# Sigmoids by tanh, inverse roots by GpSimd's power and gates as token products, in a fused recurrent-attention kernel

### What does this kernel compute?

```python
xn = (x - mean) / sqrt(var + 1e-5)
# attention, per head h
q, k, v = xn @ Wq.T, xn @ Wk.T, xn @ Wv.T
g = sigmoid(xn @ Wg.T + bg)                  # one gate per token and head
q = q * rsqrt(mean(q * q) + 1e-6) * qk_gain
k = k * rsqrt(mean(k * k) + 1e-6)
y_in = softmax(mask(q @ k.T / sqrt(128))) @ v   # inside each chunk of 64
kv = k.T @ v                                    # per chunk
gamma = exp(sum(log(g)))                        # over the chunk's tokens
state = state * gamma + kv                      # from chunk to chunk
s = (y_in + q @ state) @ Wo.T
# feed-forward
r = sigmoid(xr @ W_r.T); k = xk @ W_k.T        # xr, xk: mixes of xn and xn shifted by a token
f = r * (square(relu(k)) @ W_v.T)
out = x + s * (f * sigmoid(f))
```

### What was edited?

- Sigmoids: sigmoid(a) = (1 + tanh(a/2))/2. ScalarE computes a tanh and VectorE multiplies (tanh + 1) by the other factor in one instruction; the factor of a half goes into the scale of the square. The additions of one and the reciprocals of 512 columns are gone.
- Inverse roots: GpSimd adds epsilon and raises to the power -0.5 (`ALU.pow`), for the layer norm (128x4) and the row roots (128x16). ScalarE's Ln and Exp for them are gone. The squares of the next tile wait for the roots of the one before.
- Gates: the logits come as rows, a 32-partition group for each tile, through four matmuls at different column groups of TensorE. ScalarE takes one Exp, VectorE adds one, takes the reciprocal of 128 columns and multiplies over the tokens of a chunk; the products are put on a diagonal and spread by the matmul with ones.
- Moves: `y` goes from VectorE to GpSimd; `relu` from ScalarE to VectorE, and the square behind it to the next tile; the statistics ahead of `sg`; `ffn` behind the softmax of its tile; the layer norm's scaling is split around the softmax's Exp.
- ScalarE's table set is `exp_and_others` in place of `natural_log_exp_and_others`.

```diff
@@ -392,13 +390,14 @@
             def z_stage(s, par):
                 pe.wait_ge(xhi_ready, s + 1)
                 for j in range(NT):
-                    last = pe.matmul(MI[:, j * H:(j + 1) * H], xT[par][:, 1 + j * P:1 + (j + 1) * P],
-                                     small_wT[:, 3 * D:3 * D + H], start=True, stop=True)
+                    last = pe.matmul(MI[j * GR:(j + 1) * GR, 0:P], small_wT[:, 3 * D:3 * D + GR],
+                                     xT[par][:, 1 + j * P:1 + (j + 1) * P], start=True, stop=True,
+                                     tile_position=(0, j * GR))
                 last.then_inc(z_filled, 1)
 
             def gate_stage(s):
-                pe.wait_ge(logg_ready, s + 1)
-                pe.matmul(MI[:, 0:3 * NT * H], all_ones[:, :], log_g[:, :, :, :].rearrange("p k j h -> p (k j h)"),
+                pe.wait_ge(gdiag_ready, s + 1)
+                pe.matmul(MI[:, 0:3 * NT * H], all_ones[:, :], g_diag[:, :, :, :].rearrange("p k j h -> p (k j h)"),
                           start=True, stop=True).then_inc(gates_filled, 1)
...
-            def norm_stage(s):
-                act.wait_ge(var_ready, s + 1)
-                act.activation(ln_var[:, :], mean_var[:, :, 1], ACT.Ln, bias=eps[:, 0:1]).then_inc(lnvar_done, 1)
-                act.wait_ge(lnvar_done, s + 1)
-                act.activation(rstd[:, :], ln_var[:, :], ACT.Exp, scale=-0.5).then_inc(rstd_ready, 1)
-
...
-            def gate_log_stage(s):
-                act.wait_ge(zneg_ready, s + 1)
-                act.activation(z_l1p[:, :, :], z_neg[:, :, :], ACT.Exp).then_inc(zexp_done, 1)
-                act.wait_ge(zexp_done, s + 1)
-                act.activation(z_l1p[:, :, :], z_l1p[:, :, :], ACT.Ln, bias=1.0).then_inc(zl1p_ready, 1)
+            def gate_exp_stage(s):
+                act.wait_ge(z_filled, s + 1)
+                if s == 0:
+                    act.wait_ge(small_ready, 2)
+                need(act, gprod_ready, s * 2)
+                act.activation(z_exp[:, :], MI[:, 0:P], ACT.Exp, bias=bg_neg[:, 0:1], scale=-1.0).then_inc(zexp_ready, 1)
 
             def decay_stage(s, par):
                 act.wait_ge(gates_filled, s + 1)
                 n = NT * H
-                act.activation(q_decay[par][:, :, :, 1], MI[:, 0:n].rearrange("p (j h) -> p j h", j=NT), ACT.Exp)
-                act.activation(decay[par][:, 0, :, :].rearrange("p j h -> p (j h)"), MI[:, n:2 * n], ACT.Exp)
-                act.activation(decay[par][0:CH, 1, :, :].rearrange("p j h -> p (j h)"), MI[0:CH, 2 * n:3 * n],
-                               ACT.Exp).then_inc(decay_ready, 1)
+                act.activation(q_decay[par][:, :, :, 1], MI[:, 0:n].rearrange("p (j h) -> p j h", j=NT), ACT.Copy)
+                act.activation(decay[par][:, 0, :, :].rearrange("p j h -> p (j h)"), MI[:, 2 * n:3 * n], ACT.Copy)
+                act.activation(decay[par][0:CH, 1, :, :].rearrange("p j h -> p (j h)"), MI[0:CH, n:2 * n],
+                               ACT.Copy).then_inc(decay_ready, 1)
 
             def r_stage(s):
                 act.wait_ge(r_filled, s + 1)
-                need(act, rone_done, s)
-                act.activation(r_exp[:, :], MI[:, :], ACT.Exp, scale=-1.0).then_inc(rexp_ready, 1)
+                need(act, ffn_ready, s)
+                act.activation(r_tanh[:, :], MI[:, :], ACT.Tanh, scale=0.5).then_inc(rtanh_ready, 1)
 
             def k_stage(s):
-                act.wait_ge(k_filled, s + 1)
-                act.activation(k_relu[:, :], MI[:, :], ACT.Relu).then_inc(krelu_ready, 1)
                 act.wait_ge(krelu_ready, s + 1)
                 need(act, v_filled, s)
-                act.activation(k_act[:, :], k_relu[:, :], ACT.Square).then_inc(kact_ready, 1)
+                act.activation(k_act[:, :], k_relu[:, :], ACT.Square, scale=0.5).then_inc(kact_ready, 1)
 
             def f_stage(s):
                 act.wait_ge(ffn_ready, s + 1)
-                act.activation(f_exp[:, :], ffn[:, :], ACT.Exp, scale=-1.0).then_inc(fexp_ready, 1)
+                act.activation(f_tanh[:, :], ffn[:, :], ACT.Tanh).then_inc(ftanh_ready, 1)
...
-            def squares(b, first_job, k, dst=squared):
+            def squares(b, first_job, k, tiles_done, dst=squared):
                 act.wait_ge(proj_filled, first_job + k + 1)
+                need(act, rms_ready, tiles_done)
                 for i in range(HB):
                     last = act.activation(dst[:, k * HB + i, 0:D], PJ[k % 2][:, i * D:(i + 1) * D], ACT.Square,
                                           accum_out=ssq[b][:, k * HB + i:k * HB + i + 1])
                 last.then_inc(proj_read, 1)
 
-            def rms_stage(b, first_job, count):
-                act.wait_ge(proj_read, first_job + 4)
-                act.activation(ln_ms[:, :], ssq[b][:, :], ACT.Ln, bias=eps[:, 1:2], scale=1.0 / DK)\
-                    .then_inc(lnms_done, 1)
-                act.wait_ge(lnms_done, count)
-                act.activation(rms[b][:, :], ln_ms[:, :], ACT.Exp, scale=-0.5).then_inc(rms_ready, 1)
-
...
@@ -753,27 +738,25 @@
                     nxt = not (last_s and j == NT - 1)
                     nb = (j + 1) % 2
                     if nxt:
-                        squares(nb, job(s, j, 0), 0)
+                        squares(nb, job(s, j, 0), 0, g)
                     if g > 0:
                         attT_stage(nb, g - 1)
+                    if j == 1:
+                        k_stage(s)
                     if nxt:
-                        squares(nb, job(s, j, 0), 1)
+                        squares(nb, job(s, j, 0), 1, g)
                     if j < NT - 1:
                         v_hi_stage(s, j)
                     elif not last_s:
                         xn_hi_stage(s + 1, 1 - par)
                     if nxt:
-                        squares(nb, job(s, j, 0), 2)
-                    if j == 0 and not last_s:
-                        norm_stage(s + 1)
+                        squares(nb, job(s, j, 0), 2, g)
                     if j == 2 and not last_s:
                         mix_stage(s + 1, 1 - par)
                     if nxt:
-                        squares(nb, job(s, j, 0), 3)
+                        squares(nb, job(s, j, 0), 3, g)
                     if j == 2 and not last_s:
-                        gate_log_stage(s + 1)
-                    if nxt:
-                        rms_stage(nb, job(s, j, 0), g + 2)
+                        gate_exp_stage(s + 1)
                     makes_p = j >= 2 and not last_s
                     if j == 0:
                         r_stage(s)
@@ -785,17 +768,17 @@
                         factorsT_stage(nb, g + 2)
                     if makes_p:
                         p_stage(s + 1, 1 - par, p_heads(j, 1), job(s, j, p_at(1)))
+                    if j == 0 and not last_s:
+                        xn_stage(s + 1, 1 - par, (0, 1))
                     if j in V_BEFORE_EXP and nxt:
                         v_stage(nb, job(s, j, v_at(s, j)), 0, g)
                     if j == 0:
                         factorsT_stage(nb, g + 2)
-                        if not last_s:
-                            xn_stage(s + 1, 1 - par)
                     act.wait_ge(shifted_ready, g + 1)
                     act.activation(own[j % 2][:, :, :], own[j % 2][:, :, :], ACT.Exp, scale=SCALE)\
                         .then_inc(exp_ready, 1)
-                    if j == 0:
-                        k_stage(s)
+                    if j == 0 and not last_s:
+                        xn_stage(s + 1, 1 - par, (2, 3))
                     if nxt:
                         for i in range(1 if j in V_BEFORE_EXP else 0, 2):
                             v_stage(nb, job(s, j, v_at(s, j)), i, g)
...
-            def z_stage(s):
-                dve.wait_ge(z_filled, s + 1)
-                dve.tensor_tensor(zb[:, :, :], MI[:, 0:NT * H].rearrange("p (j h) -> p j h", j=NT),
-                                  bg_all[:, :].rearrange("p (o h) -> p o h", o=1).broadcast_to([P, NT, H]), ALU.add)\
-                    .then_inc(zb_done, 1)
-                dve.wait_ge(zb_done, s + 1)
-                dve.scalar_tensor_tensor(z_neg[:, :, :], zb[:, :, :], -1.0, zb[:, :, :], ALU.mult, ALU.min)\
-                    .then_inc(zneg_ready, 1)
-
             def gate_stage(s):
-                dve.wait_ge(zl1p_ready, s + 1)
-                for kind, rows in ((0, slice(0, CH)), (1, slice(0, P)), (2, slice(CH, P))):
-                    last = dve.scalar_tensor_tensor(log_g[rows, kind, :, :], zb[rows, :, :], 0.0, z_l1p[rows, :, :],
-                                                    ALU.min, ALU.subtract)
-                last.then_inc(logg_ready, 1)
-
-            HALF = T // 2
-
-            def r_stage(s, half):
-                dve.wait_ge(rone_done, s + 1)
-                t = slice(half * HALF, (half + 1) * HALF)
-                dve.reciprocal(r_sig[:, t], r_sig[:, t]).then_inc(rsig_done, 1)
+                dve.wait_ge(zexp_ready, s + 1)
```

(185 more changed lines are left out.)

### Where does the old version spend its time?

The page is one execution under the profiler, slowest core; times in us unless marked ns, Lnnn a source line. Parts: engine busy times, 40 slices in busy tenths (PEclk is TensorE's granted clock), DMA queues, the critical chain, the costliest instruction groups (busy, mean ns, idle before and its releaser), DMA issues.

```text
span 969.6 us, 17944 instructions
## 1 busy us (share of the span) xinstructions
PE 916.9 (95%) x5820; PEld 777.4 (80%) x5820; DVE 863.8 (89%) x1378; ACT 741.1 (76%) x3105; POOL 602.6 (62%) x511
## 2 busy tenths in 40 slices
PE   6899999999999999999999999999999999999996
PEld 5588787888888788787887888888887887878885
DVE  5798998989989898998989989899898989989896
ACT  5777878788787877778788787887878778787771
POOL 1485666757567485665757567485674856567583
PEclk9999999999999999999999999999999999999998
DMA  4212313213222222313213222122313213122131
GB/s 117 101 54 88 121 45 121 89 45 121 88 78 88 89 77 88 114 53 110 98 46 120 67 98 88 64 102 88 109 56 110 75 69 121 48 107 88 45 110 55
DMA packets 41004, 83.67 MB, mean 86 GB/s; under 512 B 3528, under 2 KB 32592, under 8 KB 32720
## 3 DMA queue, kind: packets, MB, share of 16 engines
q1 hardware_dynamic: 40912, 82.53, 24.1%
HBM read 77.80 MB, written 4.72 MB: 85 GB/s over the span
## 4 chain that ended last, share of the span: by engine, by line
PE 55%; DVE 27%; ACT 11%; issue 4%; POOL 2%; DMA 1%; POOLq 0%; ACTq 0%; DVEq 0%
PE PJ L429 25%; PE OUT L472 9%; PE SC L573 7%; PE OUT L480 6%; DVE r_sig L871 5%; PE SC L460 5%; ACT vp L715 3%; POOL att L1147 2%; ACT xn L631 2%; DVE p_q L968 2%; DVE own L1010 2%; DVE total L1017 2%; DVE woT L920 2%; ACT wqk_in L701 2%; DVE own L998 1%
## 5 line engine op out<-in xcount | busy, mean ns | idle before, releaser
L701 ACT ACTIVATE wqk_in<-PJ 128x128 f32<-128x128 f32 x1008 | 266.1, 293 | 13.4 <-PE PJ L429 11.9
L701 ACT ACTIVATION_READ_ACCUMULATOR wqk_in<-PJ 128x1 f32 x1008 | 225.8, 225 | 0.0
L1147 POOL TENSOR_TENSOR att<-own,inv_total 64x512 f32<-64x512 f32 x64 | 94.9, 1483 | 184.6 <-DVE inv_total L1019 184.6
L429 PE MATMUL PJ<-w_hi,xT_hi 128*128 128x512 f32 x384 | 180.2, 469 | 13.9 <-ACT vp L715 12.9
L429 PE MATMUL PJ<-w_lo,xT_hi 128*128 128x512 f32 x384 | 151.7, 395 | 0.0
L429 PE MATMUL PJ<-w_hi,xT_lo 128*128 128x512 f32 x384 | 151.6, 395 | 0.0
L1114 POOL TENSOR_TENSOR wo_in<-p_q,q_decay 128x512 f32<-128x512 f32 x96 | 123.2, 1301 | 32.7 <-DVE p_q L968 32.7
L1125 POOL TENSOR_TENSOR v_lo<-wv_in,v_hi 128x512 fp32r<-128x512 f32 x96 | 123.5, 1307 | 18.8 <-ACT v_hi L653 18.8
L1104 POOL TENSOR_TENSOR wv_in<-vp,v_scale 128x512 f32<-128x512 f32 x96 | 125.3, 1324 | 11.1 <-ACT vp L715 7.4
L968 DVE TENSOR_TENSOR p_q<-p_raw,factors 128x512 f32<-128x512 f32 x128 | 117.7, 960 | 15.9 <-DMA factors<-factors_hbm 13.0
L472 PEld LDWEIGHTS OUT<-vp,attT 128*128 128x128 f32 x1024 | 125.2, 193 | 6.6 <-DVE sg L1052 1.2
(11 more groups left out here) (155 smaller groups left out, 1934.8 us busy)
## 6 DMA issues: line engine op xcount, KB each, us to landing
factors<-factors_hbm SPq DMA_DIRECT2D x64, 1024.0 KB, 4.6
xs<-in_x SPq DMA_DIRECT2D x16, 256.0 KB, 4.8
y<-in_x SPq DMA_DIRECT2D x16, 256.0 KB, 2.8
out<-y SPq DMA_DIRECT2D x15, 256.0 KB, 2.3
factors_hbm<-factorsT SPq DMA_DIRECT2D x64, 8.0 KB, 1.3
wqk_in<-in_Wq SPq DMA_DIRECT2D x1, 512.0 KB, 4.5
wqk_in<-in_Wk SPq DMA_DIRECT2D x1, 512.0 KB, 4.4
wo_in<-in_Wo SPq DMA_DIRECT2D x1, 512.0 KB, 5.0
```

The costliest lines, as they stand in the source:

```text
L429: last = pe.matmul(pb[:, :], lhsT, rhs, start=(i == 0), stop=(i == len(hi_lo_pairs) - 1))
L701: last = act.activation(dst[:, k * HB + i, 0:D], PJ[k % 2][:, i * D:(i + 1) * D], ACT.Square, accum_out=ssq[b][:, k * HB + i:k * HB + i + 1])
L1147: pool.tensor_tensor(att[b][CH:P, :, CH:P], own[b][CH:P, :, :], inv_total[b][CH:P, :].rearrange("p (h o) -> p h o", o=1) .broadcast_to([CH ...
```

### How long did it take before?

| | before |
|---|---|
| time, median of 3 runs (lowest to highest) | 971.7 us (969.73 to 975.48) |
| the profiled execution's own time | 971.35 us |
| its span, first to last instruction | 969.6 us |
| TensorE matmul (PE) busy | 916.9 us, 95% |
| VectorE (DVE) busy | 863.8 us, 89% |
| ScalarE (ACT) busy | 741.1 us, 76% |
| GpSimd (POOL) busy | 602.6 us, 62% |
| granted TensorE clock, mean | 0.996 of full speed |

### What happened to the run time?

Change in run time: +20.3%.

The changed kernel takes 1169.6 us (1167.93 to 1170.42) against 972.2 us for the kernel before on the same chip: a ratio of 1.2026, 95% interval 1.1987 to 1.2065, 20% slower.

The account below looks back on a forecast made before the run. TensorE was taken to bound the kernel, 916.9 us busy of 969.6. A gain of about 1.4 us a sequence, less 0.4 and 0.4, left 0.6, times sixteen about 10 us: 962 us, range 944 to 984.

Parts of the forecast that it names:

- a new wait of 0.4 us: First tile: row roots on GpSimd, behind v_lo and y, release a transpose in TensorE's order; 0.4 us of new wait.
- The rival named for a slower end: First tile: power over a microsecond, queued with v_lo and y; transpose waits 2 us and more; about 985 us; slower 0.24.
- Most of the reciprocals' time: VectorE's long reciprocals, 55.9 and 55.8 us, removed: about 7 us a sequence, most of it off TensorE's path.
- the ceiling: TensorE's recurring waits for att, 17.1 us, and vp, 15.7 us: some 33 us, the most the change can win.
- The wait for vp: Projections on TensorE waiting for the vp evictions: 0.79 us at 396.50 should vanish, as ScalarE loses work ahead of it.
- The second tanh: ScalarE's second tanh waits for an ffn that follows att, and holds up the squares behind it: 0.4 us lost.
- The gate products: Gate products in column groups may save TensorE about 0.2 us a sequence, which no profile row prices.
- The wait for GpSimd's att: Second tile: TensorE's wait of 0.92 us for att at 411.91 falls by about 0.4 us.

### Why was the prediction wrong?

The prediction was 962 us, a gain of 10 us; measured were 1169.6 us against 972.2, a loss of 20%.

**The main cause, shown.** GpSimd's power of the row roots, 128x16, takes 3.03 us, and a transpose in TensorE's fixed order waits for it in every tile: 162.2 us over 63 waits. With that power replaced by a multiplication at the same place (0.35 us, which leaves the root out) and nothing else changed the kernel took 1013.4 us, 156 us less. The kernel before with the row roots' power alone lost 135 us, in one run. With the power on half of the columns (1.64 us) the changed kernel took 1078.6 us, in one run, so the loss follows the power's length.

**The step that failed.** The prediction allowed the relocated roots a new wait of 0.4 us, in the first tile of a sequence alone. That was an estimate from the order of the code, with no time of its own for the power: the nearest row before was a multiplication of 128x8 on GpSimd at 0.285 us, and none had a power. The measured waits of the four tiles are 4.77, 1.57, 2.85 and 1.22 us. What stood in the trace of before, and was overlooked, is how little slack the root had in every tile. ScalarE's root (start and duration) and TensorE's transpose of it, in the four tiles of one sequence:

```profile
391.29 0.22 ACT L710 ACTIVATE rms<-ln_ms 128x16 f32<-128x16 f32 x1
391.76 0.27 PE L451 MATMUL BK<-ident,rms 128*16 128x128 f32 x1
...
404.24 0.22 ACT L710 ACTIVATE rms<-ln_ms 128x16 f32<-128x16 f32 x1
405.64 0.27 PE L451 MATMUL BK<-ident,rms 128*16 128x128 f32 x1
...
419.62 0.21 ACT L710 ACTIVATE rms<-ln_ms 128x16 f32<-128x16 f32 x1
420.26 0.27 PE L451 MATMUL BK<-ident,rms 128*16 128x128 f32 x1
...
434.19 0.21 ACT L710 ACTIVATE rms<-ln_ms 128x16 f32<-128x16 f32 x1
435.85 0.27 PE L451 MATMUL BK<-ident,rms 128*16 128x128 f32 x1
```

The root ended at 391.51 in the first tile, 0.25 us ahead of the transpose; the others had 1.18, 0.43 and 1.45 us. A root that takes 2.5 us longer could hide in none of them. Slack and new wait together are 2.75, 3.28 and 2.67 us in the second to fourth tile, about the longer root and the addition of epsilon ahead of it (0.3 us), and 5.02 us in the first, where the queue of v_lo (the low part of the split v) and y (the residual addition) adds to it. The rival named for a slower end had the mechanism, a power of over a microsecond behind a queue, but counted it in one tile of four, sixteen times, and so came to about 985 us (its own figures, 1.6 us more sixteen times, give 988).

**Second term: the clock.** Nothing in the sum spoke of it, as the kernel before held 0.996. After a first tile's wait of 4.77 us the granted clock was 0.60 for the next 4.3 us, and over the run 0.942; TensorE's busy time rose by 53 us with the same matmuls. The Trainium skill's page "TensorE: Matmul & The Clock Gate" (Part 1) says that the throttled state is the default and that activity releases it; this trace agrees: the clock was 0.60 in the 4.3 us behind the wait, and 1.00 again in the 4.0 us after them. The 4.3 us hold 10 matmuls, the 4.0 us 25. The length of a wait alone does not tell whether the clock falls: behind the third tile's 2.85 us it was 0.66 over 5 us in 12 sequences and stayed at 1.00 in 3.

**Third: the small power.** The layer norm's root, 128x4, takes 1.04 us once a sequence, in GpSimd's order ahead of v_lo, y and the row roots. Replacing it by a multiplication too brought 979.5 us, 33.9 us less, two and a half times its own 13 us: the wait of the first tile fell from 2.06 to 1.18 us, behind which the clock no longer fell, and TensorE's busy time fell by 21 us.

**What was right.** Most of the reciprocals' time was off TensorE's path. With both powers replaced by multiplications and y behind the row roots the kernel took 969.9 us, a ratio of 0.9968 (0.9947 to 0.9988): VectorE was busy for 782.4 us in place of 863.8, and the whole rest of the change nets a gain of 0.3%. No variant gained more than the ceiling, TensorE's own waits of some 33 us. The wait for vp, the evicted value projection, did vanish (15.7 to 0.8 us, in that variant too). The second tanh, which waits for ffn, holds the squares and through them TensorE by 0.35 us, 0.4 having been forecast. The gate products were priced too low: four matmuls on 32-column groups keep TensorE busy for 6.8 us and not 15.3, 0.5 us a sequence where 0.2 stood; what of it reaches the kernel's time no run isolates.

**What was right by luck.** The wait for GpSimd's att (the normalised scores) in the second tile fell from 0.92 to 0.47 us, and a fall of 0.4 us had been forecast from the reciprocal that is gone. But with the row roots' power alone replaced, which left the reciprocals out too, the same wait was 0.92 to 0.94 us in 14 of 16 sequences:

```profile
495.04 1.07 PE L459 MATMUL SC<-ident,att 128*128 128x128 f32 x8 [0.92 <-POOL att L1137]
```

In the other two it was 0.46 us, and in these TensorE had waited for the row roots in the same tile, as it does in every second tile of the changed kernel. With both powers replaced it was 0.92 to 1.10 us in 11 of 16. So the shorter wait for att goes mainly with a wait for the roots ahead of it, and is no gain.

**Where the small gain went.** In that best variant 12.3 us of waits for the row roots (in the second and third tile, where half of v_lo is still ahead of them), 6.2 us behind the squares and 15.6 us for att add up to 34 us, as much as the 33 us before. The waits changed their owners.

**What stays open.** The 156, 34 and 10 us (row roots' power, small power, y moved) hold for taking the parts away in this order; through the clock they depend on each other. The variants without powers leave the roots out, so no kernel here shows the gain with the roots kept. The real powers with y behind the roots took 1140.6 us, so there the order alone was worth 29 us and not 10. A row root on VectorE by the same power was not tried.

### What carries over to other kernels?

Before a function moves to an engine on which the profile has no row of it, measure it there; a power on GpSimd costs per column, and four columns already took 1.04 us. Price a relocated step by its slack at the consumer that works in a fixed order, here 0.25 to 1.45 us, in every tile, and not by the engines' busy shares: GpSimd was busy for 62% and had room for the 210 us of powers, but not at that moment. Removing 81 us from VectorE, mostly off the path, came with a net gain of 0.3%, and a wait on the bounding engine can cost its own length and then the clock.

### What did the runs show of the hardware?

- GpSimd's power (two float32 operands, exponent -0.5): 1.04 us for 128x4, 1.64 us for 128x8, 3.03 us for 128x16; a multiplication of 128x16 took 0.32 to 0.37 us, less than an eighth of the power. The Trainium skill's page "GPSIMD Engine Reference" (section 3) has an elementwise addition take about twice as long on GpSimd as on VectorE; this case's rows agree for the halves of att, which are multiplications (64x512: 1.48 us on GpSimd, 0.68 us on VectorE). No row has a power on VectorE.
- The granted clock over the 5 us behind a wait for the roots: in the changed kernel 0.52 to 0.71 behind all 14 waits of 4.7 us and more, 0.66 behind 12 of 15 waits of 2.85 us, 1.00 behind all of 1.2 to 1.6 us; with the row roots' power replaced 0.66 to 0.68 behind 13 of 14 waits of 2.05 to 2.23 us; with the real powers and y behind the roots it stayed at 1.00 behind one of 3.46 us.
- A small VectorE instruction can be stretched: `shift` (128x4) took 0.19 us before and 1.09 us after, where GpSimd starts v_lo at the same moment, and the same with the statistics' power replaced (1.07 us). With both powers replaced and y moved it ended at 449.68, where the first half of v_lo (448.39 to 449.6) had just ended. That the two contend for memory was not isolated by a run.
- Loading 32-column weights for the gate logits took 0.108 us each, against 0.192 us for the 128-column loads that they replace.
